# The last tile's nine gathers of a quad, paced by exponentials across the quad's end

**Profile.** How to read it: one execution, slowest core, us unless ns; L and a number is a source line. 1 busy time by engine, 2 the same in 40 slices (tenths; PEclk the granted TensorE clock), 3 DMA queues, 4 the chain that set the end, 5 groups by cost and what they waited for, 6 DMA issues and landing times. The chain is left out here.

```text
span 7857.1 us, 169752 instructions
## 1 busy us (share of the span) xinstructions
PE 7105.8 (90%) x61039; PEld 2134.7 (27%) x61039; DVE 4790.7 (61%) x12112; ACT 6803.3 (87%) x5386; POOL 1176.6 (15%) x1165
## 2 busy tenths in 40 slices
PE   5556999999999999999999999999999999999987
PEld 2551222222222222222222222222222222222224
DVE  6985555555556766676766766676665455454653
ACT  2326999999999999999999999999999999999851
POOL 1752111111111121111111121111100000000000
PEclk8878999999999999999999999999999999999988
DMA  7754545454555455454545455454533243332338
GB/s 219 215 157 114 136 109 137 106 139 113 126 119 138 113 127 135 105 144 100 140 105 133 113 137 136 104 135 110 137 82 85 68 95 85 75 95 67 93 93 252
DMA packets 1512279, 961.55 MB, mean 122 GB/s; under 512 B 315721, under 2 KB 1415433, under 8 KB 1510802
## 3 DMA queue, kind: packets, MB, share of 16 engines
q1 hardware_dynamic: 1418562, 646.15, 34.0%
q0 software_dynamic: 92880, 304.42, 14.2%
HBM read 404.07 MB, written 76.38 MB: 61 GB/s over the span
## 5 line engine op out<-in xcount | busy, mean ns | idle before, releaser
L1155 ACT ACTIVATE e<-sc 128x1536 f32<-128x1536 f32 x4192 | 5720.6, 1576 | 307.4 <-PE sc L1057 181.8
L1089 PE MATMUL acc<-e,v_cur 128*9 128x512 f32 x25152 | 3337.4, 600 | 63.2 <-DVE acc_sb L992 63.2
L1057 PE MATMUL sc<-b_unit,a_cur 32*128 32x512 f16 x14592 | 1919.7, 387 | 315.7 <-ACT e L1155 207.5
L1057 PEld LDWEIGHTS sc<-b_unit,a_cur 32*128 32x128 f16 x14592 | 474.8, 91 | 3512.6 <-ACT e L1155 2534.8
L1051 DVE STREAM_TRANSPOSE e_turned<-e_turned 128x1024 f32<-128x1024 f32 x896 | 1065.9, 1222 | 125.8 <-DMA e_turned<-e_kept 95.3
L1155 ACT ACTIVATE e_kept<-sc 128x1536 f32<-128x1536 f32 x672 | 950.3, 1525 | 91.7 <-DMA e_turned<-e_kept 55.7
L628 POOL DMA_INDIRECT room<-table,idx_st x432 | 469.8, 1088 | 2304.0 <-ACT e L1155 1439.3
L628 POOL DMA_INDIRECT corners<-table,idx_st x441 | 421.6, 956 | 1992.5 <-ACT e L1155 1160.6
L1089 PE MATMUL acc<-e_kept,v_cur 128*9 128x512 f32 x4032 | 700.8, 597 | 0.0
L1089 PEld LDWEIGHTS acc<-e,v_cur 128*9 128x9 f32 x25152 | 402.5, 89 | 861.3 <-issue 769.9
L1080 PE MATMUL acc<-e_turned,v_cur 128*9 128x256 f32 x7168 | 470.9, 380 | 0.0
(11 more groups left out here) (396 smaller groups left out, 5205.6 us busy)
## 6 DMA issues: line engine op xcount, KB each, us to landing
e_turned<-e_kept SPq DMA_DIRECT2D x3584, 128.0 KB
table<-pix SPq DMA_DIRECT2D x8, 2304.0 KB, 13.6
ew<-in_ew SPq DMA_DIRECT2D x12, 1024.0 KB, 8.0
ew<-in_ew SPq DMA_DIRECT2D x48, 256.0 KB, 6.8
x_ch<-in_x SPq DMA_DIRECT2D x4, 2048.0 KB, 9.2
qn<-q SPq DMA_DIRECT2D x64, 128.0 KB
ctx<-ctx_t SPq DMA_DIRECT2D x128, 64.0 KB, 1.8
out<-e_exp SPq DMA_DIRECT2D x32, 256.0 KB, 2.1
```

The lines of the kernel that those rows point to most:

```text
L1057: last = self.nc.tensor.matmul(self.sc[k % self.SC][:, i, :], self.a[rows, t * P:(t + 1) * P], self.bst[u % 2][rows, :], start=True, stop= ...
L1089: last = self.nc.tensor.matmul(self.acc[32 * h:32 * h + self.E1, :], self.v[:, t, h, :], src, start=(i == 0), stop=(i == self.UNIT - 1))
L1155: self.nc.scalar.activation(out, self.sc[k % self.SC][:], ACT.Exp, scale=1.0 / HD ** 0.5).then_inc(self.exp_done, 1)
```

**Timings so far.**

- profiled execution: 7858.95 us, span 7857.1 us
- TensorE matmul busy: 7105.8 us (90%)
- ScalarE busy: 6803.3 us (87%)
- VectorE busy: 4790.7 us (61%)
- GpSimd busy: 1176.6 us (15%)
- exponentials, L1155: 4192 to `e`, 672 to `e_kept`
- gathers, L628: 432 to `room`, 441 to `corners`
- gathers of the stage before, L436: 288
- DMA queue of all gathers (q0): 304.42 MB, 14.2% of 16 engines

**Reference program.**

```
v1 = pad_x[n_idx, y1i, x1i]      # and v2, v3, v4: the four corners, for 9 taps
value = (hh * hw * v1 + hh * lw * v2 + lh * hw * v3 + lh * lw * v4) * mask[..., None]
out = jnp.einsum('nhwkc,ock->nohw', value, dcn_w.reshape(out_c, in_c, kk))
...
scores = jnp.einsum('bhsd,bhtd->bhst', q, q) / np.sqrt(D)
attn = jax.nn.softmax(scores, axis=-1)
ctx = jnp.einsum('bhst,bhtd->bhsd', attn, q)
```

**Patch.** In quads 4 to 10 the nine gathers of the last tile (`p == QPAIRS - 1`, `i == 1`) wait for steps 302, 304, ..., 318 counted from the quad's start; 304 is the first step of the next quad. Before, their waits were for steps inside the quad's last unit. The loop of GpSimd is split in two for it. The gathers, their order and their other waits stay. (`QPAIRS` is 4, `LAG // QPAIRS` is 4, `CONV_END` is 12, `TAPS` is 9, `at.SC` is 2 and `exp_done` starts at 2.)

```
+        def gathers(qd, p, late=False):
             n = qd * QPAIRS + p
             for i, (m, s) in enumerate(((n + LEAD + 1, 1), (n + LEAD + 2, 0))):
                 for k in range(TAPS):
-                    u, at_k = divmod(p * OLD_PAIR + GATHER_AT[i][k], OLD_UNIT)
-                    step = unit_step[u] + at_k * (unit_step[u + 1] - unit_step[u]) // OLD_UNIT
+                    if i == 1 and late:
+                        step = at.QUAD_STEPS + -2 + 2 * k
+                    else:
+                        u, at_k = divmod(p * OLD_PAIR + GATHER_AT[i][k], OLD_UNIT)
+                        step = unit_step[u] + at_k * (unit_step[u + 1] - unit_step[u]) // OLD_UNIT
                     pool.wait_ge(at.exp_done, qd * at.QUAD_STEPS + (step + at.SC))
                     pool.sem_inc(r.passed, 1)
                     conv.gather_pool(pool, m, s, range(k, k + 1))
 
-        with pool.Fori(0, CONV_END - 1) as qd:
+        with pool.Fori(0, LAG // QPAIRS) as qd:
             for p in range(QPAIRS):
                 gathers(qd, p)
+        with pool.Fori(LAG // QPAIRS, CONV_END - 1) as qd:
+            for p in range(QPAIRS):
+                gathers(qd, p, p == QPAIRS - 1)
```

More of the change, by code:

```diff
@@ L1680, in _ @@
         conv.gather_pool(pool, LEAD + 1, 0, range(TAPS))
-        def gathers(qd, p):
+        def gathers(qd, p, late=False):
             n = qd * QPAIRS + p
```

**Effect.** The kernel needs nearly the same time, 0.12% more.

After the change the kernel takes 7874.24 us, before it 7865.01 us, medians of 40 runs each; the ratio is 1.0012, 95% interval 1.0007 to 1.0016. It is slower by a little over a thousandth, 9.2 us. One of the 40 runs after, 8111.07 us at a granted clock of 0.87 where the others have 0.963 to 0.967, is left out of the ratio.

What follows compares the result with a forecast made beforehand. The prediction took ScalarE's exponentials to set the pace where the change acts. No gain from spreading the burst and 0.3 us lost at each of seven ends, 2 us in all, gave 7866 us, between 7854 and 7878.

Steps and rivals of the forecast that it cites:

- No gain: Quad's end: TensorE stands 2.12 us before two score steps, 3.06 us without a burst, so spreading the burst gives nothing.
- The place of the gathers: End of quad 4: last gather goes at 2787.5, the one ahead at 2784.8, neither on a critical path.
- The cost of two gathers: Within the sixteen shuffling transfers: 1.9 us of gathers against 2.5 us free, mostly fits; 0.3 us an end, 2 us in all.
- The strongest way to the slower side: Both gathers push the transfers back whole, with some of the third: 2.4 us at seven ends, 7881 us; slower by over 0.2% 0.10.

**Why the prediction was right about the outcome and too small in its cost.**

**The main cause of the measured outcome** is that the last two of the nine gathers now share the sixteen DMA engines with the next quad's first sixteen shuffling transfers, which the second group of kept exponentials waits for. At the seven changed quad ends this wait grew from 18.05 to 26.82 us in all, and the kernel from 7865.01 to 7874.24 us. From the first transfer to the kept exponentials it is 14.27 us on average where it was 13.30. With only these two gathers late it is 14.07 us; with all nine across the quad's end but none among the transfers, 13.11 us; with five among them 17.71 us, and the kernel at 1.0052 of its time. So this stretch grows with the gathers among the transfers. That it is the largest term is read from single profiled executions: of the 15.5 us between them over the seven quads it makes 6.8, and what it brings on behind it, told below, 4.9. The times themselves show it only for the five gathers. With only the last two late the kernel took 1.0006 of its time, with the nine one step apart and none among the transfers 1.0005, and both intervals hold 1.

**No gain, right.** The forecast was that spreading the burst frees nothing, as TensorE's wait at the quad's end comes from going round its loop. That wait stays: at the end of quad 4 ScalarE waits 2.03 us for the scores behind it before the change and 1.94 us after.

**The place of the gathers, right.** The last two were put at 2784.8 and 2787.5 us at the end of quad 4; they went at 2785.54 and 2788.22.

**The cost of two gathers, mis-sized.** The prediction reckoned 1.9 us of work against 2.5 us of room in the transfers, said that most of it fits, and so put 0.3 us an end, 2 us in all. Measured is 0.97 us an end, 6.8 us in all. The room was taken from a DMA share of 0.78 in one 5 us window of the kernel before, and that step failed: with the gathers beside the transfers the share of that window is 1.08, so 1 is no upper limit of this number, and the rest to 1 is not what is free. With five gathers 0.88 us of each comes through, near the 0.96 us that one takes by the prediction's estimate (14.2% of 7857.1 us over 1161 gathers, from the profile before). Why about half of it comes through for two gathers and nearly all for five is not shown. The page "DMA: Bandwidth & Descriptors" of the Trainium skill says under "Queues, rings and completion order" that each DMA engine takes turns, packet by packet, between the queues that have work for it. The trace agrees as far as it goes: SyncE issues its sixteen transfers in about the same time with two gathers (11.70 us at the end of quad 4) as without (11.49 us), and the share goes to 1.08, so packets of both queues are under way together while the last transfer lands later.

**Left out: the transfers start later.** The prediction took their start, 2785.13, as fixed. It hangs on VectorE's result and on SyncE's own turn round its loop, and both were slower on average with paced gathers in flight: VectorE's wait there was 3.53 us against 3.05, the time between the two transfers that SyncE issues around its turn 3.59 us against 3.39, and the shuffling transfers started 0.35 us later after the closing exponentials (most of it at three of seven ends). With the nine gathers one step apart, none among the transfers, the start was 0.62 us later, at every end, and only VectorE's part had grown. The page "Runtime: NRT & Kernel Launch" of the Trainium skill, under "Instruction fetch mechanics", states that a taken branch to instructions outside the loaded pages waits for them to come by DMA. What these runs show is the wait and that it is longer with gathers in flight; that it is this load that the gathers hold up was not tried by itself.

**Left out: the clock behind the longer wait.** While the kept exponentials wait, TensorE runs dry, and behind the wait its granted clock was below 1.00 (0.50 to 0.81 in the first 5 us) at one of seven ends before, at six after, and at all seven with the gathers six steps later. At the 19 ends of all six kernels where it stayed at 1.00, the time from the second kept group to the third is 44.13 to 44.15 us; at the 23 others it is 44.81 to 46.36 us. So the lower clock cost about 0.7 to 2.2 us an end, and between the two profiled executions 4.9 us. Another 1.2 us are one stretch ahead of the end of quad 10 with the clock at 0.80 and 0.86; that the change brought it on is not shown. The length of ScalarE's wait alone does not say whether the clock falls: it stayed at 1.00 behind one of 3.23 us and fell behind one of 2.75 us, both in the kernel before. The page "TensorE: Matmul & The Clock Gate" of the Trainium skill, under "What's actually happening", says that the engine is held at half its clock unless it is active, and the windows agree: with the gathers six steps later 0.50 behind a window with no matmul, and 1.00 again in the next.

**The strongest way to the slower side**, both gathers pushed through whole, was put at 7881 us, 17 us above the kernel before; the forecast of 7866 us was 2 us above it. The measured 9.2 us lie about half way between. That they stayed inside the range up to 7878 us is owed to its width: the one cost that was reckoned came out more than three times as large, and two more stood in no sum.

**What to carry to other kernels.**

Pacing gathers instead of sending them in a burst helps only if the burst stands in somebody's way. Look at both ends of the move: here the burst ended nine microseconds ahead of transfers that ScalarE waits for, and spreading it pushed its tail into them. When transfers end a wait, reckon every gather among them at its full engine time (0.4 to 0.9 us of 0.96 came through here), however free the engines look by their share, and add what TensorE loses at the lower clock behind the longer wait.

**What the runs showed of the hardware that was not expected.**

- Sixteen transfers issued in 11.5 to 11.7 us landed so much later with five gathers beside them that ScalarE's wait for them ended 4.4 us later on average, counted from the first transfer, with no change in how fast they were issued (11.56 us at the end of quad 6).
- The wait of VectorE as it goes round its loop is not fixed: 2.82 us on average when the burst was over some 2 us ahead of it, 3.69 us when gathers went out from just before it to shortly after it began (one step apart).
- A wait of 7.46 us for transfers was followed by a window with the clock at 0.50, one of 5.36 us by windows at 0.55 and 0.77.
- In a stretch paced by ScalarE the lower clock of TensorE still cost time: the same work took 44.13 to 44.15 us at 19 quad ends with the clock at 1.00, and 0.7 to 2.2 us more at the 23 ends where it was lower at the start.
